# Angles ahead of parts, a wait for each scaling, and a panel behind the loop: a five-part reordering of a vision tower's prelude

## The chip, the cores and the metric

The kernel runs on the 8 cores of one Trainium2 chip. Each core has 4 of the 32 images; no core talks to another. The metric is the device time of the slowest core in microseconds. "Step" below is one of the 16 steps of the token loop, counted from 0.

## The reference

One layer of a vision transformer, in float32:

- tokens: for each image a diagonal state space layer makes a kernel of 128 tokens x 1024 positions: `K = sum over 64 states of Wc * exp(dt * Lambda * pos)`, with complex `Wc = W * (exp(dtL) - 1) * conj-reciprocal((exp(1024 dtL) - 1) * Lambda)`; real part. A class token is put ahead of the 128.
- attention with 32 heads of 32, 8 key and value heads, rotary embedding, causal mask, softmax, on the layer-normalised tokens, and the residual.
- a linear layer whose 1024 x 1024 weights are a sum of four matrices of +1 and -1, each row of each scaled by its own step width (`alphas`): `W_q = sum(alphas * bases)`; again on layer-normalised tokens, and the residual.

## The kernel before, in words

The instructions of each engine are written out by hand, in order, with a semaphore for each dependence; the engines are TensorE, VectorE, ScalarE, GpSimd, and SP, which only issues DMAs. Nothing is planned by a scheduler: what stands first in an engine's list runs first. `prelude` is the part before attention, `transformer` the rest.

**Angles and magnitudes.** The exponential of the position is split into three factors: 1024 positions are 16 (A) x 8 (C) x 8 (D). For each factor there is a table of angles (in turns), reduced to half a turn by adding and subtracting a large number, then a sine and a cosine on ScalarE, and a magnitude (an exponential, `mag`). VectorE makes the angles of D and C, GpSimd those of A (L374, 128x2048), which VectorE rounds (L590) and GpSimd reduces (L381). `turns` is the angle of one step. VectorE then works out `Wc` from the angles `y` and puts it together with W as `U`.

**Weights of the last layer.** `alphas` are split by VectorE into three bf16 parts (L566 to L572). GpSimd multiplies the parts with a mask to selection matrices `pick` (L368: first for chunks 0 and 1, then for 2 to 7), TensorE multiplies these with the bases (L699; eight chunks of 96 matmuls, six ahead of the token loop, two behind steps 2 and 5), ScalarE copies the result out of PSUM (`copy_weights`, L447), and SP stores each pair of chunks to DRAM.

**The token loop.** 16 steps of 8 tokens (`STEPS`). In each step GpSimd makes two products, B2 = C2 x D2 and G2 = U2 x A2 (L416, L417), VectorE makes G1 = U x A1 and B1 = C1 x D1 (L681, L682) and adds G1 and G2 (L685), TensorE multiplies B and G (32 matmuls, L719), ScalarE evicts the tokens (L493), and SP stores them to DRAM in `x_tok`. Three buffers (`DEEP`) let GpSimd and VectorE run ahead of TensorE: step i waits until step i - 3 is multiplied. The tables A1 and A2 are scaled by their magnitudes in quarters, the first ahead of the loop, the others in steps 1, 4 and 7 (`A_QUARTERS`): A2 on GpSimd (L394), A1 on VectorE (L654), which counts `a1_scaled`.

**Rows.** The stored tokens are read back as rows of 1024 in quarters (`load_quarter`, behind the steps in `ROWS_AFTER`; the queue order is SP's list), normalised, transposed by TensorE (L738; later tiles in `transformer`, L1345), and split into a high and a low part, for matmuls in three passes. In the loop ScalarE takes the sums and squares of a tile of rows (L507, L515) and the variance (L518), GpSimd the power -1/2 (`norm_parts`, L406), ScalarE normalises (L524). The last such tile is read in step 11 and normalised behind the loop; the class token is the first. The rows of the last quarter are read when the last steps are stored, and normalised by VectorE.

**Panels.** The weights of attention come in panels of 256 columns, 1 MB, each split into a high part (ScalarE) and a low part (a subtraction of 128x2048). In the loop two panels are loaded: the key panel 1, its high part behind step 5, and its low part on VectorE ahead of step 9 (L668, `SECOND_LOW_AFTER`, counts `key_low`); and panel 0, whose low part GpSimd makes behind the loop (L422), once `key_low` is there. SP's loads of panels 2 and 3 wait for that. The first matmuls behind the loop (`ck`, `kp`) are those of the key panel.

Of the kernel before, what the change touches and what calls it, by code (L numbers as in the profile page):

```python
# [8 lines left out]
F32 = mybir.dt.float32  # L9
F32R = mybir.dt.float32r  # L10
BF16 = mybir.dt.bfloat16
ALU = mybir.AluOpType
# [17 lines left out]
NA, NC, ND = 16, 8, 8  # L30
# [10 lines left out]
NPARTS = 3  # L41
# [60 lines left out]
def prelude(nc, mem, io, block, scope):  # L102
# [13 lines left out]
    before = lambda i, lag: [t for t, first in enumerate(START) if min(first + lag, STEPS) == i]  # L116
    PANEL_AFTER = (0, 1)
    SPLIT_AFTER = (9, 5)
    SECOND_LOW_AFTER = 9
    CHUNK_AFTER = {2: LATE, 5: LATE + 1}  # L120
    STORE_AFTER = {1: 2, 6: 3}
    ROWS_AFTER = {4: 0, 9: 1, 12: 2}
    A_QUARTERS = {1: 1, 4: 2, 7: 3}
    with ExitStack() as ctx:
# [12 lines left out]
        turns = sb("turns", [P, H])  # L137
# [22 lines left out]
        w1, w2 = early(1, 12 * H, H * NB), early(0, 0, H * NB)  # L160
# [187 lines left out]
        @block.gpsimd  # L348
        def _(pool):
            G_ = nc.gpsimd  # L350

            def load_bases(c):

                need(pool, wf_ready, c - NBASE + 1)
                pool.dma_start(base[c % NBASE][:], io["bases"][:, PER * c:PER * (c + 1)]).then_inc(
                    base_loaded[c % NBASE], 16)

            G_.memset(mem["minus_half"][:], -0.5).then_inc(half_ready, 1)
            for c in range(NBASE):
                load_bases(c)  # L360
            pool.wait_ge(half_ready, 1)

            v = alpha_part[:].rearrange("p b r -> p (b r)")

            def make_pick(chunks):
                cols = slice(NPARTS * PER * chunks.start, NPARTS * PER * chunks.stop)
                shape = [P, cols.stop - cols.start, OB]
                G_.tensor_tensor(pick[:, cols], deltab[:].unsqueeze(1).broadcast_to(shape),  # L368
                                 v[:, cols].unsqueeze(2).broadcast_to(shape), ALU.mult).then_inc(pick_ready, 1)

            pool.wait_ge(parts_ready, 1)
            make_pick(range(0, 2))
            pool.wait_ge(turns_ready, 1)
            G_.tensor_tensor(grid(A2, NA), *outer(turns[:], "A"), ALU.mult).then_inc(a_phase, 1)  # L374

            pool.wait_ge(a_round, 1)
            make_pick(range(2, CHUNKS))
            load_bases(NBASE)

            pool.wait_ge(c_phase, 2)  # L380
            G_.tensor_tensor(A2, A2, whole[:, 0:SZ["A"]], ALU.subtract).then_inc(a_reduced, 1)  # L381
            load_bases(NBASE + 1)

            pool.wait_ge(mag_ready, 1)
            for k, t in enumerate((C1, C2)):
                pool.wait_ge(c_sin, k + 1)
# [12 lines left out]

            pool.wait_ge(u_ready, 1)  # L400

            def norm_parts(i):
                for t in before(i, RSTD):
                    r = tile_rows(t)
                    pool.wait_ge(var_ready, t + 1)
                    G_.tensor_tensor(rstd[r], var[r], mem["minus_half"][r], ALU.pow).then_inc(rstd_ready, 1)  # L406

            for i in range(STEPS):
                norm_parts(i)
                if i in A_QUARTERS:  # L410
                    scale_a2(A_QUARTERS[i])

                need(pool, multiplied, i - DEEP + 1)
                if i % (STEPS // A_CUTS) == 0:
                    pool.wait_ge(a2_scaled, i // (STEPS // A_CUTS) + 1)
                G_.tensor_tensor(b_view(B2[i % DEEP]), *b_product(C2, D2, i), ALU.mult).then_inc(b2_ready, 1)  # L416
                G_.tensor_tensor(g_view(G2[i % DEEP]), *g_product(U2, A2, i), ALU.mult).then_inc(g2_ready, 1)  # L417
            norm_parts(STEPS)

            pool.wait_ge(mem["split_high"], 2)  # L420
            pool.wait_ge(key_low, 1)
            G_.tensor_tensor(mem["w0"][:, 1].rearrange("p i n -> p (i n)"), mem["stage"][0][:],  # L422
                             mem["w0"][:, 0].rearrange("p i n -> p (i n)").bitcast(F32),
                             ALU.subtract).then_inc(mem["split_low"], 2)

        @block.scalar
        def _(act):
# [13 lines left out]
            def copy_weights(n):  # L441
                p = n // 2
                act.wait_ge(wf_ready, n + 1)
                if n % 2 == 0:

                    need(act, wf_stored[p % 2], 16 * (p // 2))
                nc.scalar.activation(wfs[p % 2][:, :, P * (n % 2):P * (n % 2) + P], pW[min(n, LATE) % 2 if n < LATE else 1][:],  # L447
                                     ACT.Copy).then_inc(wf_copied, 1)
# [7 lines left out]
            magnitudes("A")  # L456

            copy_weights(0)
            copy_weights(1)
            act.wait_ge(y_phase, 1)  # L460
            nc.scalar.activation(sin_y, phase_y[:], ACT.Sin, scale=TURN).then_inc(y_sin, 1)
            act.wait_ge(y_sin, 1)
            nc.scalar.activation(half2, two(sin_y[:, 2 * H:4 * H]), ACT.Square).then_inc(half2_ready, 1)
            act.wait_ge(d_phase, 1)
            nc.scalar.activation(D1a[:], D2, ACT.Abs).then_inc(d_abs, 1)
            act.wait_ge(c_phase, 2)
# [71 lines left out]
        def _(dve):  # L538
            n = [0]

            def link(ins):
                n[0] += 1
                ins.then_inc(chain, 1)
                dve.wait_ge(chain, n[0])
# [17 lines left out]
                e = slice(E0[name], E0[name] + NEXP[name])  # L562
                last = V.tensor_scalar(eshift[:, e], exps[:, e], g[:, k + 1:k + 2], None, ALU.add)
            last.then_inc(a_ready, 1)
            dve.wait_ge(alpha_loaded, 32)
            V.tensor_copy(deltab[:], delta[:])  # L566
            for k in range(NPARTS):
                last = V.tensor_copy(alpha_part[:, :, k], alpha[k][:])
                if k + 1 < NPARTS:
                    link(last)  # L570
                    link(V.tensor_tensor(alpha[k + 1][:], alpha[k][:], alpha_part[:, :, k], ALU.subtract))
            last.then_inc(parts_ready, 1)  # L572
            dve.wait_ge(a_ready, 1)
            V.tensor_scalar(turns[:], a[:, 1, :], 1.0 / TWO_PI, None, ALU.mult).then_inc(turns_ready, 1)
            turns_p = pG[:, 0:H]
# [4 lines left out]
            link(V.tensor_scalar(k_d, pD[:], MAGIC, MAGIC, ALU.add, ALU.subtract))  # L580
            V.tensor_tensor(D2, pD[:], k_d, ALU.subtract).then_inc(d_phase, 1)

            dve.wait_ge(z_ready, 1)
            yv = pU[:].rearrange("p (s r h) -> p s r h", s=2, r=2)
            V.tensor_scalar(yv[:, 0], z[:, :, 1, :], 1.0 / TWO_PI, None, ALU.mult)
# [73 lines left out]
            def low_parts(t):  # L659
                for half in range(2):  # L660
                    dve.wait_ge(high_ready, 2 * t + half + 1)
                    high, low, source = tile_parts(t, half)
                    V.tensor_tensor(low, source, high.bitcast(F32), ALU.subtract).then_inc(low_ready, 1)

            for i in range(STEPS):
                if i == SECOND_LOW_AFTER:
                    dve.wait_ge(mem["split_high"], 1)
                    V.tensor_tensor(mem["w1"][:, 1].rearrange("p i n -> p (i n)"), mem["stage"][1][:],  # L668
                                    mem["w1"][:, 0].rearrange("p i n -> p (i n)").bitcast(F32),
                                    ALU.subtract).then_inc(key_low, 1)  # L670
                if i == LOW_AFTER:
                    low_parts(0)
                u = i % DEEP

                need(dve, multiplied, i - DEEP + 1)
                need(dve, g_ready, i)
                if i in A_QUARTERS:
                    scale_a1(A_QUARTERS[i])
                if i % (STEPS // A_CUTS) == 0:
                    dve.wait_ge(a1_scaled, i // (STEPS // A_CUTS) + 1)  # L680
                V.tensor_tensor(g_view(pG[:]), *g_product(pU[:], A1, i), ALU.mult).then_inc(g1_ready, 1)  # L681
                V.tensor_tensor(b_view(B1[u]), *b_product(C1, pD, i), ALU.mult).then_inc(b1_ready, 1)  # L682
                dve.wait_ge(g1_ready, i + 1)
                dve.wait_ge(g2_ready, i + 1)
                V.tensor_tensor(G[u], pG[:], G2[u], ALU.add).then_inc(g_ready, 1)  # L685
            low_parts(1)
            mem["low_of_last_rows"] = lambda: low_parts(2)

# [821 lines left out]
```

## Time and profile before

| | us |
|---|---|
| median of 3 runs | 321.69 (320.96 to 322.05) |
| the profiled execution | 321.24 |
| its span, core 7 (slowest) | 319.4 |
| spans of the cores 0 to 7 | 318.8, 318.6, 316.4, 318.6, 317.7, 317.4, 319.4, 319.4 |
| granted TensorE clock, mean of the cores 0 to 7 | 0.925, 0.930, 0.930, 0.929, 0.940, 0.930, 0.936, 0.929 |
| TensorE matmul busy | 265.2 (83%) |
| VectorE busy | 209.9 (66%) |
| ScalarE busy | 163.9 (51%) |
| GpSimd busy | 158.3 (50%) |

The span runs from the first to the last instruction of a core; the time of an execution is some 1.8 us longer than the span of its slowest core. Busy shares are means over the whole: TensorE is the busiest in attention and the last layer, GpSimd and VectorE up to 85 us. A granted clock of 1.00 is 2.4 GHz, 0.50 is 1.2 GHz. The prelude ends and attention begins at about 88 to 98 us.

### The profile page before, as it was taken

To read this page: it belongs to the slowest core of one execution; us is meant where nothing else is said; L and a number is where in the kernel's file an instruction comes from. 1 tells how busy PE (TensorE), PEld (TensorE's weight loads), DVE (VectorE), ACT (ScalarE), POOL (GpSimd) and SP (SyncE) were. 2 spreads that over 40 slices of the span, in tenths; PEclk is the share of its full clock that TensorE was granted. 3 is DMA by queue.
4 is the path that set the end of the run, shared out by engine and by line. 5 is a ranking of instruction groups with operands and counts; after the bars stand their busy time and mean duration, and the time that the engine had idled before them with its cause. 6 is when DMAs were issued, how large, how long until landed. Compare 5 with 4: busy or idle time off the path is not lost.

```text
span 319.4 us, 7667 instructions; the slowest of 8 cores (316.4 to 319.4 us)
## 1 busy us (share of the span) xinstructions
PE 265.2 (83%) x3084; PEld 237.9 (74%) x3084; DVE 209.9 (66%) x371; ACT 163.9 (51%) x446; POOL 158.3 (50%) x129
## 2 busy tenths in 40 slices
PE   0347539557599999999999699999999989999996
PEld 0347438557498988997876367877887879999995
DVE  1899978999757744376949778796897654321111
ACT  2899807185725120037868867877987624300000
POOL 3568999979740375840595994000010437660000
PEclk9985557787999999999999989999999999999999
DMA  5956998764666672403133033000000040511111
GB/s 117 381 210 207 336 279 238 230 231 111 134 173 193 187 222 119 133 0 103 40 123 133 0 132 134 2 2 0 3 3 0 2 131 2 181 38 49 45 40 51
DMA packets 17203, 37.66 MB, mean 118 GB/s; under 512 B 9840, under 2 KB 12432, under 8 KB 13840
## 3 DMA queue, kind: packets, MB, share of 16 engines
q1 hardware_dynamic: 15872, 28.76, 30.2%
q0 software_dynamic: 1152, 8.39, 7.4%
q8 instruction: 25, 0.41, 0.5%
q14 instruction: 10, 0.08, 0.1%
q10 hardware_dynamic: 144, 0.02, 0.1%
HBM read 24.57 MB, written 8.40 MB: 103 GB/s over the span
## 4 chain that ended last, share of the span: by engine, by line
PE 59%; POOL 17%; DVE 9%; issue 5%; DMA 5%; ACT 4%; SPq 0%; DVEq 0%; POOLq 0%; ACTq 0%
PE pI L1311 32%; PE pS L1311 14%; POOL work L416 5%; POOL work L417 4%; PE pT L1416 4%; DMA p_delta<-in_delta 3%; PE pS L1405 2%; PE pO L1433 2%; ACT pr L1139 2%; PE pW L719 2%; POOL after_queries L1053 2%; POOL C L387 1%; DMA xn<-x_tok 1%; PE pI L1345 1%; POOL phase L394 1%
## 5 line engine op out<-in xcount | busy, mean ns | idle before, releaser
L1139 ACT ACTIVATE pr<-pr,top 128x128 f32<-128x128 f32 x128 | 49.5, 394 | 25.2 <-DVE top L1257 25.2
L1311 PE MATMUL pI<-w,th 128*128 128x256 f32 x208 | 39.2, 288 | 1.3 <-DVE x L1296 1.2
L699 PE MATMUL pW<-pick,base 128*128 128x32 bf16 x768 | 21.6, 187 | 21.8 <-POOL pick L368 17.6
L719 PE MATMUL pW<-work 128*64 128x64 f32 x512 | 23.6, 260 | 18.7 <-DVE work L685 9.5
L699 PEld LDWEIGHTS pW<-pick,base 128*128 128x128 bf16 x768 | 21.0, 103 | 22.4 <-POOL pick L368 17.7
L719 PEld LDWEIGHTS pW<-work 128*64 128x64 f32 x512 | 21.4, 171 | 20.6 <-issue 13.9
L1296 DVE TENSOR_TENSOR x<-pI,x 128x256 f32<-128x256 f32 x37 | 15.5, 420 | 31.3 <-PE pI L1311 31.3
L1091 POOL TENSOR_TENSOR rs<-rs,rope 128x512 f32<-128x512 f32 x10 | 18.7, 1874 | 31.4 <-DVE rs L1205 20.4
L1311 PEld LDWEIGHTS pI<-w,th 128*128 128x128 f32 x208 | 32.3, 191 | 2.5 <-DVE x L1296 1.5
L1151 ACT ACTIVATE pt<-pT 128x512 f32<-128x512 f32 x32 | 18.9, 592 | 20.7 <-PE pT L1416 14.5
L1311 PE MATMUL pI<-w,tl 128*128 128x256 f32 x104 | 29.4, 282 | 0.0
L1311 PE MATMUL pI<-wh,th 128*128 128x256 f32 x96 | 28.5, 297 | 0.0
L1311 PE MATMUL pI<-wl,th 128*128 128x256 f32 x96 | 27.3, 284 | 0.0
L1311 PE MATMUL pI<-wh,tl 128*128 128x256 f32 x96 | 27.2, 284 | 0.0
L1139 ACT ACTIVATION_READ_ACCUMULATOR pr<-pr,top 128x1 f32 x128 | 24.7, 193 | 0.0
L1253 DVE TENSOR_TENSOR pr<-pS,mask 128x512 f32<-128x512 f32 x32 | 21.6, 674 | 3.5 <-PE pS L1405 3.5
L1080 POOL COPY last_tokens<-rec 128x512 f32<-128x512 f32 x8 | 6.8, 852 | 34.1 <-DVE rec L1265 34.1
L1257 DVE TENSOR_REDUCE top<-pr 128x4 f32<-128x516 f32 x32 | 22.1, 691 | 1.1
L1416 PE MATMUL pT<-ident,pr 128*128 128x128 f32 x128 | 20.1, 281 | 2.7 <-ACT pt L1151 2.6
L1311 PEld LDWEIGHTS pI<-wh,th 128*128 128x128 f32 x96 | 18.5, 193 | 4.2 <-issue 4.2
L1311 PE MATMUL pI<-th,w 128*128 128x512 f32 x64 | 20.8, 397 | 0.0
L1311 PEld LDWEIGHTS pI<-w,tl 128*128 128x128 f32 x104 | 19.8, 191 | 0.0
(243 smaller groups left out, 774.7 us busy)
## 6 DMA issues: line engine op xcount, KB each, us to landing
stage<-in_panels SPq DMA_DIRECT2D x10, 1024.0 KB, 5.0
base<-in_bases POOLq DMA_DIRECT2D x8, 1024.0 KB, 9.7
wf<-wfs SPq DMA_DIRECT2D x4, 1024.0 KB, 6.3
stage<-wf SPq DMA_DIRECT2D x4, 1024.0 KB, 5.4
x<-x_tok SPq DMA_DIRECT2D x4, 512.0 KB, 9.1
out_tokens<-x SPq DMA_DIRECT2D x16, 128.0 KB, 2.3
x_tok<-xk SPq DMA_DIRECT2D x10, 128.0 KB, 3.7
wfs<-x_tok SPq DMA_DIRECT2D x2, 512.0 KB, 4.6
```

The costliest lines, as they stand in the source:

```text
L416: G_.tensor_tensor(b_view(B2[i % DEEP]), *b_product(C2, D2, i), ALU.mult).then_inc(b2_ready, 1)
L417: G_.tensor_tensor(g_view(G2[i % DEEP]), *g_product(U2, A2, i), ALU.mult).then_inc(g2_ready, 1)
L699: last = nc.tensor.matmul(pW[n % 2 if n < LATE else 1][:, i, OB * b:OB * (b + 1)], base[n % NBASE][:, b, P * i:P * (i + 1)], pick[:, NPART ...
L719: last = nc.tensor.matmul(pK[i % 2][64 * r:64 * r + NB * NA, q * NBT:(q + 1) * NBT], G[u][:, h * NB * NA:(h + 1) * NB * NA], b[u][:, h * N ...
L1091: nc.gpsimd.tensor_tensor(both(rs[r % 2][:]), both(rs[r % 2][:]), sin, ALU.mult).then_inc(sin_done, 1)
L1139: last = nc.scalar.activation(v, v, ACT.Exp, scale=-1.0, bias=top[par][:, 4 * j + m:4 * j + m + 1], accum_out=sums[par][:, 4 * j + m:4 * j ...
L1151: nc.scalar.activation(pt[j][:], pT[:], ACT.Copy).then_inc(pt_copied, 1)
L1253: V_.tensor_tensor(v, four(pS[j]), mask[:].unsqueeze(1).broadcast_to([P, 4, T]), ALU.add).then_inc(masked, 1)
L1257: V_.tensor_reduce(tops(top[par], j), with_zero(pr[par], j), AX.X, ALU.min).then_inc(top_ready, 1)
L1296: V_.tensor_tensor(res, bank[:, 0:PW], res, ALU.add).then_inc(item_taken, 1)
L1311: last = nc.tensor.matmul(out, lhs(a, i), rhs(b, i), start=(i == blocks.start and k == 0), stop=(i == blocks.stop - 1 and k == 2))
L1416: last = nc.tensor.transpose(pT[:, m * T:(m + 1) * T], pr[u % 2][:, c:c + T], ident[:])
```

## The change

- VectorE: the turns and the angles of D (`turns`, `pD`, `k_d`, `D2`) stand ahead of the three parts of the step widths, not behind them.
- GpSimd: the angles of A stand ahead of the first selection matrix.
- ScalarE: the copy of chunk 1 stands behind the sines and the square of `y`, not ahead of them.
- GpSimd: in steps 1, 4 and 7, between the scaling of A2 and the products of the step, a wait until VectorE has scaled A1's quarter.
- VectorE: the low part of the key panel stands behind the token loop, ahead of the low parts of the rows, not ahead of step 9.

```
--- before.py
+++ after.py
@@ -116,7 +116,6 @@
     before = lambda i, lag: [t for t, first in enumerate(START) if min(first + lag, STEPS) == i]
     PANEL_AFTER = (0, 1)
     SPLIT_AFTER = (9, 5)
-    SECOND_LOW_AFTER = 9
     CHUNK_AFTER = {2: LATE, 5: LATE + 1}
     STORE_AFTER = {1: 2, 6: 3}
     ROWS_AFTER = {4: 0, 9: 1, 12: 2}
@@ -368,11 +367,10 @@
                 G_.tensor_tensor(pick[:, cols], deltab[:].unsqueeze(1).broadcast_to(shape),
                                  v[:, cols].unsqueeze(2).broadcast_to(shape), ALU.mult).then_inc(pick_ready, 1)
 
+            pool.wait_ge(turns_ready, 1)
+            G_.tensor_tensor(grid(A2, NA), *outer(turns[:], "A"), ALU.mult).then_inc(a_phase, 1)
             pool.wait_ge(parts_ready, 1)
             make_pick(range(0, 2))
-            pool.wait_ge(turns_ready, 1)
-            G_.tensor_tensor(grid(A2, NA), *outer(turns[:], "A"), ALU.mult).then_inc(a_phase, 1)
-
             pool.wait_ge(a_round, 1)
             make_pick(range(2, CHUNKS))
             load_bases(NBASE)
@@ -409,6 +407,8 @@
                 norm_parts(i)
                 if i in A_QUARTERS:
                     scale_a2(A_QUARTERS[i])
+
+                    pool.wait_ge(a1_scaled, A_QUARTERS[i] + 1)
 
                 need(pool, multiplied, i - DEEP + 1)
                 if i % (STEPS // A_CUTS) == 0:
@@ -456,11 +456,11 @@
             magnitudes("A")
 
             copy_weights(0)
-            copy_weights(1)
             act.wait_ge(y_phase, 1)
             nc.scalar.activation(sin_y, phase_y[:], ACT.Sin, scale=TURN).then_inc(y_sin, 1)
             act.wait_ge(y_sin, 1)
             nc.scalar.activation(half2, two(sin_y[:, 2 * H:4 * H]), ACT.Square).then_inc(half2_ready, 1)
+            copy_weights(1)
             act.wait_ge(d_phase, 1)
             nc.scalar.activation(D1a[:], D2, ACT.Abs).then_inc(d_abs, 1)
             act.wait_ge(c_phase, 2)
@@ -562,6 +562,16 @@
                 e = slice(E0[name], E0[name] + NEXP[name])
                 last = V.tensor_scalar(eshift[:, e], exps[:, e], g[:, k + 1:k + 2], None, ALU.add)
             last.then_inc(a_ready, 1)
+            dve.wait_ge(a_ready, 1)
+            V.tensor_scalar(turns[:], a[:, 1, :], 1.0 / TWO_PI, None, ALU.mult).then_inc(turns_ready, 1)
+            turns_p = pG[:, 0:H]
+            link(V.tensor_scalar(turns_p, a[:, 1, :], 1.0 / TWO_PI, None, ALU.mult))
+
+            k_d, k_y = whole[:, 2048:3072], whole[:, 3072:3584]
+            link(V.tensor_tensor(grid(pD[:], ND), *outer(turns_p, "D"), ALU.mult))
+            link(V.tensor_scalar(k_d, pD[:], MAGIC, MAGIC, ALU.add, ALU.subtract))
+            V.tensor_tensor(D2, pD[:], k_d, ALU.subtract).then_inc(d_phase, 1)
+
             dve.wait_ge(alpha_loaded, 32)
             V.tensor_copy(deltab[:], delta[:])
             for k in range(NPARTS):
@@ -570,16 +580,6 @@
                     link(last)
                     link(V.tensor_tensor(alpha[k + 1][:], alpha[k][:], alpha_part[:, :, k], ALU.subtract))
             last.then_inc(parts_ready, 1)
-            dve.wait_ge(a_ready, 1)
-            V.tensor_scalar(turns[:], a[:, 1, :], 1.0 / TWO_PI, None, ALU.mult).then_inc(turns_ready, 1)
-            turns_p = pG[:, 0:H]
-            link(V.tensor_scalar(turns_p, a[:, 1, :], 1.0 / TWO_PI, None, ALU.mult))
-
-            k_d, k_y = whole[:, 2048:3072], whole[:, 3072:3584]
-            link(V.tensor_tensor(grid(pD[:], ND), *outer(turns_p, "D"), ALU.mult))
-            link(V.tensor_scalar(k_d, pD[:], MAGIC, MAGIC, ALU.add, ALU.subtract))
-            V.tensor_tensor(D2, pD[:], k_d, ALU.subtract).then_inc(d_phase, 1)
-
             dve.wait_ge(z_ready, 1)
             yv = pU[:].rearrange("p (s r h) -> p s r h", s=2, r=2)
             V.tensor_scalar(yv[:, 0], z[:, :, 1, :], 1.0 / TWO_PI, None, ALU.mult)
@@ -663,11 +663,6 @@
                     V.tensor_tensor(low, source, high.bitcast(F32), ALU.subtract).then_inc(low_ready, 1)
 
             for i in range(STEPS):
-                if i == SECOND_LOW_AFTER:
-                    dve.wait_ge(mem["split_high"], 1)
-                    V.tensor_tensor(mem["w1"][:, 1].rearrange("p i n -> p (i n)"), mem["stage"][1][:],
-                                    mem["w1"][:, 0].rearrange("p i n -> p (i n)").bitcast(F32),
-                                    ALU.subtract).then_inc(key_low, 1)
                 if i == LOW_AFTER:
                     low_parts(0)
                 u = i % DEEP
@@ -683,6 +678,10 @@
                 dve.wait_ge(g1_ready, i + 1)
                 dve.wait_ge(g2_ready, i + 1)
                 V.tensor_tensor(G[u], pG[:], G2[u], ALU.add).then_inc(g_ready, 1)
+            dve.wait_ge(mem["split_high"], 1)
+            V.tensor_tensor(mem["w1"][:, 1].rearrange("p i n -> p (i n)"), mem["stage"][1][:],
+                            mem["w1"][:, 0].rearrange("p i n -> p (i n)").bitcast(F32),
+                            ALU.subtract).then_inc(key_low, 1)
             low_parts(1)
             mem["low_of_last_rows"] = lambda: low_parts(2)
```

## Rows read from the trace of the kernel before

**Rows 1.** The chain that ended last, 8 to 100 us: start, us, what.
```profile
25.16 1.24 POOL phase L381
...
58.12 2.01 issue
...
65.72 1.07 POOL work L416
...
73.03 1.99 PE pW L719 x32
```

**Rows 2.** Timeline, TensorE: start, us, instruction [idle before, releaser].
```profile
13.00 5.30 PE L699 MATMUL pW<-pick,base 128*128 128x32 bf16 x192 [13.00 <-POOL pick L368]
...
98.64 1.09 PE L1345 MATMUL pI<-ident,xn 128*128 128x128 f32 x8 [0.40 <-DVE xn L1194]
```

**Rows 3.** Timeline, VectorE.
```profile
10.12 0.18 DVE L566 CAST p_deltab<-p_delta 128x32 bf16<-128x32 f32 x1 [0.51 <-DMA p_delta<-in_delta]
...
43.03 0.95 DVE L654 TENSOR_TENSOR A<-A,mag 128x512 f32<-128x512 f32 x1
...
59.23 4.95 DVE L654 TENSOR_TENSOR A<-A,mag 128x512 f32<-128x512 f32 x1
...
67.88 3.10 DVE L668 TENSOR_TENSOR w<-stage,w 128x2048 fp32r<-128x2048 f32 x1
...
84.23 0.69 DVE L685 TENSOR_TENSOR work<-pG,work 128x512 f32<-128x512 f32 x1
```

**Rows 4.** Timeline, GpSimd.
```profile
11.48 1.47 POOL L368 TENSOR_TENSOR pick<-p_deltab,alpha_part 128x768 bf16<-128x768 bf16 x1 [7.87 <-DVE alpha_part L568]
...
43.39 1.51 POOL L416 TENSOR_TENSOR work<-C,phase 128x512 f32<-128x512 f32 x1
...
62.59 1.05 POOL L417 TENSOR_TENSOR work<-U,phase 128x512 f32<-128x512 f32 x1
...
68.79 3.10 POOL L417 TENSOR_TENSOR work<-U,phase 128x512 f32<-128x512 f32 x1
...
82.24 1.06 POOL L417 TENSOR_TENSOR work<-U,phase 128x512 f32<-128x512 f32 x1
85.53 0.55 POOL L406 TENSOR_TENSOR p_rstd<-p_var,minus_half 128x1 f32<-128x1 f32 x1 [2.23 <-ACT p_var L518]
```

**Rows 5.** Timeline, ScalarE.
```profile
19.53 1.94 ACT L447 ACTIVATE wfs<-pW 128x1024 f32<-128x1024 f32 x2
...
22.78 0.63 ACT L461 ACTIVATE stage<-phase_y 128x512 f32<-128x512 f32 x1
...
75.04 0.38 ACT L493 ACTIVATE last_tokens<-pW 128x256 f32<-128x256 f32 x1 [3.29 <-PE pW L719]
...
81.28 1.06 ACT L507 ACTIVATE D1a<-wfs 128x1024 f32<-128x1024 f32 x1 [2.05 <-DMA wfs<-x_tok]
```

**Rows 6.** Timeline, SP's DMA queue.
```profile
67.28 1.28 SPq L314 DMA_DIRECT2D wf<-wfs  x1
...
75.97 0.39 SPq L99 DMA_DIRECT2D wfs<-x_tok  x1
```

**Rows 7.** Timeline, VectorE, a panel's low half later on.
```profile
103.83 2.28 DVE L1230 TENSOR_TENSOR wl<-stage,wh 128x2048 fp32r<-128x2048 f32 x1
```

**Rows 8.** Windows, core 7: us, busy by engine, granted clock, DMA.
```profile
82.00:86.00 4.00, 1.62 (x48) 1.40 (x45) 3.90 (x7) 3.66 (x11) 1.77 (x3) 1.00 0.48 73
```

**Rows 9.** Windows, core 6.
```profile
82.00:86.00 4.00, 1.36 (x36) 1.28 (x38) 3.36 (x6) 3.58 (x11) 1.31 (x3) 0.89 0.45 48
86.00:90.00 4.00, 4.00 (x43) 3.88 (x42) 1.07 (x2) 3.01 (x6) 4.00 (x2) 0.50 0.82 212
```

**Rows 10.** The chain that ended last on core 6.
```profile
87.77 1.90 PE pW L738 x8
89.67 3.89 PE pI L1311 x24
93.56 2.87 PE pS L1311 x24
```

More of the change, by code:

```diff
@@ L118, in prelude @@
     SPLIT_AFTER = (9, 5)
-    SECOND_LOW_AFTER = 9
     CHUNK_AFTER = {2: LATE, 5: LATE + 1}
@@ L369, in make_pick @@
                                  v[:, cols].unsqueeze(2).broadcast_to(shape), ALU.mult).then_inc(pick_ready, 1)
+            pool.wait_ge(turns_ready, 1)
+            G_.tensor_tensor(grid(A2, NA), *outer(turns[:], "A"), ALU.mult).then_inc(a_phase, 1)
             pool.wait_ge(parts_ready, 1)
             make_pick(range(0, 2))
-            pool.wait_ge(turns_ready, 1)
-            G_.tensor_tensor(grid(A2, NA), *outer(turns[:], "A"), ALU.mult).then_inc(a_phase, 1)
             pool.wait_ge(a_round, 1)
@@ L411, in _ @@
                     scale_a2(A_QUARTERS[i])
+                    pool.wait_ge(a1_scaled, A_QUARTERS[i] + 1)
                 need(pool, multiplied, i - DEEP + 1)
@@ L458, in _ @@
             copy_weights(0)
-            copy_weights(1)
             act.wait_ge(y_phase, 1)
@@ L463, in _ @@
             nc.scalar.activation(half2, two(sin_y[:, 2 * H:4 * H]), ACT.Square).then_inc(half2_ready, 1)
+            copy_weights(1)
             act.wait_ge(d_phase, 1)
@@ L564, in _ @@
             last.then_inc(a_ready, 1)
+            dve.wait_ge(a_ready, 1)
+            V.tensor_scalar(turns[:], a[:, 1, :], 1.0 / TWO_PI, None, ALU.mult).then_inc(turns_ready, 1)
+            turns_p = pG[:, 0:H]
+            link(V.tensor_scalar(turns_p, a[:, 1, :], 1.0 / TWO_PI, None, ALU.mult))
+            k_d, k_y = whole[:, 2048:3072], whole[:, 3072:3584]
+            link(V.tensor_tensor(grid(pD[:], ND), *outer(turns_p, "D"), ALU.mult))
+            link(V.tensor_scalar(k_d, pD[:], MAGIC, MAGIC, ALU.add, ALU.subtract))
+            V.tensor_tensor(D2, pD[:], k_d, ALU.subtract).then_inc(d_phase, 1)
             dve.wait_ge(alpha_loaded, 32)
@@ L572, in _ @@
             last.then_inc(parts_ready, 1)
-            dve.wait_ge(a_ready, 1)
-            V.tensor_scalar(turns[:], a[:, 1, :], 1.0 / TWO_PI, None, ALU.mult).then_inc(turns_ready, 1)
-            turns_p = pG[:, 0:H]
-            link(V.tensor_scalar(turns_p, a[:, 1, :], 1.0 / TWO_PI, None, ALU.mult))
-            k_d, k_y = whole[:, 2048:3072], whole[:, 3072:3584]
-            link(V.tensor_tensor(grid(pD[:], ND), *outer(turns_p, "D"), ALU.mult))
-            link(V.tensor_scalar(k_d, pD[:], MAGIC, MAGIC, ALU.add, ALU.subtract))
-            V.tensor_tensor(D2, pD[:], k_d, ALU.subtract).then_inc(d_phase, 1)
             dve.wait_ge(z_ready, 1)
@@ L665, in _ @@
             for i in range(STEPS):
[L666 to L670, printed above, removed]
                 if i == LOW_AFTER:
@@ L685, in _ @@
                 V.tensor_tensor(G[u], pG[:], G2[u], ALU.add).then_inc(g_ready, 1)
+            dve.wait_ge(mem["split_high"], 1)
+            V.tensor_tensor(mem["w1"][:, 1].rearrange("p i n -> p (i n)"), mem["stage"][1][:],
+                            mem["w1"][:, 0].rearrange("p i n -> p (i n)").bitcast(F32),
+                            ALU.subtract).then_inc(key_low, 1)
             low_parts(1)
```

## The prediction

> **What bounds the kernel now.** I read the spans of all cores first: 316.4 to 319.4 us, both dies level, so this is an undisturbed execution, and core 7, the slowest, can be read alone. Then the chain that ended last, stage by stage, then the timelines of VectorE, GpSimd, ScalarE and the DMA queue over the first 100 us, because every edit lies there.
>
> In the chain [rows 1] GpSimd takes over at 25.16 us (reduction of the A angles) and keeps it, through the scalings and the token loop, nearly without a gap. At 58.12 us TensorE, in the middle of step 5's matmuls, issues nothing for 2.01 us; from there TensorE sets the order until step 6 is multiplied, and GpSimd starts step 9 at 65.72. From 65.72 to 84.9 VectorE and GpSimd pace the loop together at 2.0 us a step. What ends the loop is a round trip: the last tokens are stored, read back as rows, normalised, and transposed at 98.64 [rows 2]. Behind 98.64 TensorE is nearly always busy to the end, so what the first 98.64 us lose or gain should come out at the end one for one, if nothing else moves.
>
> **The start: D angles and A angles ahead.** VectorE idles 0.51 us at 10.12 for the alphas [rows 3]. The D angles now fill that hole, and the rest of VectorE's list comes about 0.45 us earlier, the C angles with it, so GpSimd's reduction starts at some 24.7 instead of 25.16. GpSimd makes the A angles while VectorE makes those of D; the parts of the step widths are there only at about 15.0 (the first selection matrix followed them at 11.48 [rows 4]), so that matrix (1.47 us) runs 15.1 to 16.6, and TensorE's first two chunks (5.30 us from 13.00 [rows 2]) end at 22.0. The copy of chunk 0 can still start at 19.53, where ScalarE's exponentials end [rows 5]. The copy of chunk 1 is what would now be late, and it is moved behind the sines of y: the same 0.97 us in another place, and as the sines started at 22.78 behind both copies [rows 5], they start at 21.8 and the copy at about 22.8, 0.8 us after chunk 1 is ready. The store of the first weights goes 2.4 us later to SP's queue, where nothing is behind it until chunk 3 is copied. Were the 0.8 us gone, each microsecond more would delay ScalarE's sines of C and A, which GpSimd waits for. Gain at the start of the loop: 0.45 us, bounds 0 and 0.51.
>
> **GpSimd waits for each scaling of A1.** The three waits stand between the scaling of A2 and the B2 product of steps 1, 4 and 7. Queued behind them are both of GpSimd's products, and the sum on VectorE and the matmuls of the step wait for these. In step 1 VectorE's scaling runs 43.03 to 43.98 [rows 3] while GpSimd's product beside it takes 1.51 us [rows 4] instead of 1.07 [rows 1]: the two already exclude each other there. With the wait the product starts at 44.05 and ends at 45.1 instead of 44.9: 0.2 us lost, and the same in step 4. These 0.4 us eat the 0.45 us of the start. In step 7 it is different: VectorE's scaling takes 4.95 us [rows 3], from 59.23 to 64.18, because GpSimd's instructions follow each other without a gap until 63.64 [rows 4] and VectorE doesn't get in. With the wait it is done at 60.1, 4.1 us earlier, and GpSimd's steps 7 and 8 end 0.65 us later, at 64.3. But step 9 may start only when step 6 is multiplied (65.65), and TensorE gets there by its own chain. So I cost the third wait at nothing on the path in either direction; its cover is that wait of 2.1 us on GpSimd. Without the cover it would be between -4.1 (VectorE alone pacing) and +0.65.
>
> The Trainium skill (SBUF — State Buffer, "Who interferes with whom") says that a VectorE instruction with two SBUF inputs and a GpSimd instruction that reads SBUF exclude each other, and that the second to issue waits for the first one to finish. By that rule the scaling of step 7 would have run as soon as GpSimd's scaling of A2 was over, in under 0.9 us, and the third wait would only cost; the row with 4.95 us [rows 3] does not agree, the second waited through four more instructions. The sum is the same by both, as step 9 waits for TensorE.
>
> **The low key panel behind the loop.** It is taken out between steps 8 and 9, where VectorE spends 3.10 us on it [rows 3] and GpSimd's product beside it takes 3.10 instead of 1.05 [rows 4]. GpSimd from 65.72: its last product ended at 83.30 [rows 4]; minus 2.05 us for the block and minus 0.64 us for its idle time ahead of step 12 (step 9 was multiplied late, at 73.03, with TensorE at half clock for 1.99 us [rows 1]; that gap closes), so it ends at 80.6. VectorE's last sum was 84.23 to 84.91 [rows 3]; now it ends at about 81.35, 3.55 us earlier.
>
> The evictions move as well. Step 9 was evicted at 75.04 [rows 5], its store and the load of the rows of quarter 1 (75.97 [rows 6]) followed. Now step 9 is multiplied at about 70.3 and evicted at 71.7; the load also waits for the last weight store, issued at 67.28 [rows 6], so it goes out between 72.3 and 73.2 and ScalarE, which idled 2.05 us until 81.28 for it [rows 5], can start at 77.9 to 78.5: 2.8 to 3.3 us earlier. The variance for the last normalisation is then there at 82.1 to 82.7.
>
> Here the moved work comes back. The subtraction needs about 2.28 us when nothing disturbs it (the same shape at 103.83 [rows 7]), that is 81.35 to 83.6. GpSimd's power for rstd (0.55 us [rows 4]) reads SBUF too and is wanted at 82.1 to 82.7, in the middle. Bounds: if it gets in at once, the path gains 2.8 us or more; if it stands as GpSimd's product stood at 68.79 [rows 4], it ends at 84.15. Before, it ended at 86.09 (85.53 + 0.56). I take the second, as that row is the same pair of engines and the same subtraction: **the normalisation of the last rows, the last evictions and the round trip behind them come 1.9 us earlier.** The low parts of the rows of quarter 0 stand behind the panel too, on VectorE; the transposes that need their place in PSUM wait for ScalarE until 85.8, 2.2 us after the panel. GpSimd's own subtraction of panel 0, which waits for the key panel and has SP's next panel loads behind it, starts right after rstd, so 1.9 us earlier too. The panel is wanted by TensorE at 87: hidden.
>
> **What the clock may take back.** TensorE idles more at the loop's end in the new order: steps 14 and 15 still wait for ScalarE, and behind step 15 there are now some 1.9 us until the rows are normalised. Core 7 kept the full clock there (1.00, which is 2.4 GHz [rows 8]); core 6, a little less busy in the same stretch, fell to 0.50 (1.2 GHz) at 86 [rows 9], and its 8 transposes took 1.90 and the next 24 matmuls 3.89 us [rows 10], against 1.09 for 8 transposes [rows 2] and 2.87 for 24 matmuls [rows 10]. That is 1.8 us. The matmuls of the key panel on core 7 end 0.4 us before the transposes at 98.64 [rows 2], so if core 7 falls too, the path through TensorE gains only 1.9 - 1.8 + 0.4 = 0.5 us. Bounds 0.5 and 1.9; some cores already pay for the low clock, some would start to, and the slowest decides: I take the middle, 1.2 us.
>
> **Sum.** Start +/-0 (0.45 won, 0.4 lost, and TensorE's pause behind it), third wait 0, key panel and clock -1.2. The profiled execution took 321.24 us (span 319.4 and 1.8 around it), so 320.0; it lies 0.45 below the median of the runs, 321.69, so the median to expect is 320.5 us.
>
> **Rivals.**
> Rstd isn't held up: the subtraction starts later than I think or the power slips in ahead of it. All of 2.8 to 3.3 us arrive, less what the clock takes: 321.7 - 2.8 = 318.9. For it: half a microsecond decides the order. Against it: the block at 68.79 [rows 4]. Chance 0.14.
> The gain is hidden anyway: the rows of quarter 1 don't come earlier, because the load stays behind the weight store or the transfer takes longer in a busier queue (bound: issue at 75.97 as now), or the clock falls on every core. Between 0 and -0.5: 321.5. For it: core 6's clock [rows 9] and a weight store ahead of the load [rows 6]. Against: nothing else holds the load after 73. Chance 0.24.
> The other side: TensorE falls to 1.2 GHz behind step 15 and stays there through both parts of the key panel's matmuls, not only the first 24. Two more groups of 24 at 3.89 instead of 2.87 and 8 transposes at 1.90 instead of 1.09 cost 2.8 us more: +2.3, so 324.0. It decides once more than the first 24 matmuls and a good half of the next run low. Against it: core 6 was back behind the first 24 [rows 10]. With a longer pause inside step 5 it is the one way to slower that I see. Chance 0.10.
> My own forecast (rstd held up, the clock lost on some cores) has 0.52; its own range is 319.6 to 321.3. About 0.3% (1.0 us) is what this measurement tells from no change. Faster by more: 0.14, 0.38 of my own case, 0.05 of the hidden one: 0.57. Slower by more: the third rival and 0.01 of the second, 0.11. Within: 0.32. The range for 8 in 10 goes from the first rival to just above no change: 318.7 to 321.9.
>
> **What would show it in the changed kernel.** VectorE without the gap at 10 us; GpSimd's reduction at about 24.7; the scaling of step 7 under 1 us; GpSimd's step 9 still near 65.6, behind TensorE; no product of 3.1 us on GpSimd; VectorE's last sum ending near 81.4, then the panel for about 2.3 us, and rstd on GpSimd longer than 0.55 us or later than its variance; the round trip ending in transposes near 97 on the cores with full clock. Wrong would be: step 9 much earlier or later than 65.7 (then TensorE's pause moved), the ScalarE read of the rows still at 81, or a granted clock of 0.5 beyond 90.

## The result, and the profile after

The changed kernel takes 319.81 us (median of 20 runs, 317.55 to 341.38) against 321.88 (20 runs, 320.96 to 322.69). The ratio is 0.9928, 95% interval 0.9909 to 0.9948: faster by 2.3 us by the ratio, 2.1 by the medians. Runs in which one die ran longer at a lower clock are left out of the ratio; the 341.38 is one of them.

The profiled execution took 317.55 us. Spans of its cores (us, mean granted clock):

```profile
core 0: 312.9 us, clock 0.950
core 1: 311.1 us, clock 0.951
core 2: 315.6 us, clock 0.951
...
die 0 (median of its cores): 313.9 us, clock 0.951
die 1 (median of its cores): 313.3 us, clock 0.948
```

Core 2 is the slowest, with 315.6; the mean of the eight spans is 313.5, where it was 318.3. This pair flatters the change: the profiled execution of the changed kernel is the fastest of its 20. Over the 17 runs that the ratio uses, the mean core took 315.1 us and the slowest 317.8; the kernel before, in its runs beside the experiments, took 318.0 to 318.3 on the mean core and 319.9 to 320.3 on the slowest. So the mean core gained some 3 us and the slowest some 2.3.

Core 2 is also ahead of core 7 before by its start: its first exponential runs at 5.77 us (6.99 there), and GpSimd's first product of the loop starts at 38.17:

```profile
38.17 1.32 POOL L416 TENSOR_TENSOR work<-C,phase 128x512 f32<-128x512 f32 x1 [0.17 <-POOL phase L392]
```

On core 7 before that was 39.88:

```profile
39.88 1.32 POOL L416 TENSOR_TENSOR work<-C,phase 128x512 f32<-128x512 f32 x1 [0.17 <-POOL phase L394]
```

So 1.7 us of every difference below between these two cores are there before the loop begins, 1.2 of them from the landing of a load. From the last transposes to the end of the core it is 219.0 to 221.3 us on all cores before and after, so what the first 98 us gain does arrive at the end.

VectorE on core 2 (start, us, instruction), to be laid beside [rows 3]:

```profile
57.95 0.88 DVE L654 TENSOR_TENSOR A<-A,mag 128x512 f32<-128x512 f32 x1
...
78.72 0.69 DVE L680 TENSOR_TENSOR work<-pG,work 128x512 f32<-128x512 f32 x1
79.33 2.28 DVE L682 TENSOR_TENSOR w<-stage,w 128x2048 fp32r<-128x2048 f32 x1
81.53 1.28 DVE L663 TENSOR_TENSOR tl<-pW,th 128x512 fp32r<-128x512 f32 x2
```

The scaling of step 7 takes 0.88 us, not 4.95. The last sum (L680) ends at 79.4, then come the panel (L682) and the low parts (L663). GpSimd on the same core, beside [rows 4] and [rows 1]:

```profile
23.45 4.54 POOL L379 TENSOR_TENSOR phase<-phase,work 128x2048 f32<-128x2048 f32 x1 [1.81 <-DVE C L600]
...
58.91 1.07 POOL L416 TENSOR_TENSOR work<-C,phase 128x512 f32<-128x512 f32 x1 [0.63 <-DVE A L654]
...
63.76 1.07 POOL L416 TENSOR_TENSOR work<-C,phase 128x512 f32<-128x512 f32 x1 [0.73 <-PE pW L718]
...
66.82 1.06 POOL L417 TENSOR_TENSOR work<-U,phase 128x512 f32<-128x512 f32 x1
...
77.55 1.07 POOL L417 TENSOR_TENSOR work<-U,phase 128x512 f32<-128x512 f32 x1
79.66 2.36 POOL L404 TENSOR_TENSOR p_rstd<-p_var,minus_half 128x1 f32<-128x1 f32 x1 [1.04 <-ACT p_var L518]
```

The reduction of the A angles starts at 23.45, no product takes 3.1 us, step 9 starts at 63.76, the last product ends at 78.6. Counted from the loop's start, step 9 is hardly earlier than before (25.6 us behind it, 25.8 on core 7 before). The power for rstd takes 2.36 us instead of 0.55: it stood from 79.66 until the panel's subtraction was through at 81.6. ScalarE and TensorE, beside [rows 5] and [rows 2]:

```profile
5.77 0.42 ACT L430 ACTIVATE dt<-logdt 128x256 f32<-128x256 f32 x1 [3.31 <-DMA logdt<-in_log_dt]
...
68.36 0.36 ACT L493 ACTIVATE last_tokens<-pW 128x256 f32<-128x256 f32 x1
...
75.41 1.06 ACT L507 ACTIVATE D1a<-wfs 128x1024 f32<-128x1024 f32 x1 [1.02 <-DMA wfs<-x_tok]
...
82.06 0.30 ACT L522 ACTIVATE p_bias<-p_mean,p_rstd 128x1 f32<-128x1 f32 x1 [2.21 <-POOL p_rstd L404]
```

```profile
15.34 5.16 PE L698 MATMUL pW<-pick,base 128*128 128x32 bf16 x192 [15.34 <-POOL pick L367]
...
83.68 1.97 PE L737 MATMUL pW<-ident,wfs 128*128 128x128 f32 x8 [1.71 <-ACT wfs L524]
...
95.34 1.03 PE L1344 MATMUL pI<-ident,xn 128*128 128x128 f32 x8
```

Step 9 is evicted at 68.4, ScalarE reads the rows of quarter 1 at 75.4, and the normalisation of the last rows waits 2.21 us for the power. The first selection matrix releases TensorE at 15.34, not at 13.00. The last transposes start at 95.34, 57.2 us behind the loop's start; on core 7 before it was 58.8. The granted clock by windows (us, busy of TensorE, loads, VectorE, ScalarE, GpSimd, clock, DMA), beside [rows 8, 9]:

```profile
78.00:82.00 4.00, 2.76 (x59) 2.46 (x54) 4.00 (x5) 1.82 (x5) 2.96 (x3) 0.72 0.65 156
82.00:86.00 4.00, 2.32 (x11) 2.32 (x12) 2.99 (x7) 2.99 (x6) 4.00 (x2) 0.50 0.43 103
86.00:90.00 4.00, 4.00 (x34) 4.00 (x33) 1.66 (x3) 0.28 (x1) 1.20 (x4) 0.93 0.67 194
```

TensorE fell to 1.2 GHz at the loop's end, and the 8 transposes of L737 took 1.97 us. The pause of 1.71 us for the held power is not what brought the clock down: behind a pause of 1.21 us the matmuls of step 15 had already taken 1.98 us, where those of step 14 took 1.15.

```profile
80.00 1.98 PE L718 MATMUL pW<-work 128*64 128x64 f32 x32 [1.21 <-ACT xk L493]
```

Core 0 of the same execution shows the other way it can go, GpSimd and then TensorE:

```profile
78.90 0.55 POOL L404 TENSOR_TENSOR p_rstd<-p_var,minus_half 128x1 f32<-128x1 f32 x1 [0.42 <-ACT p_var L518]
```

```profile
82.22 1.16 PE L737 MATMUL pW<-ident,wfs 128*128 128x128 f32 x8 [1.54 <-DVE tl L663]
...
92.58 1.04 PE L1344 MATMUL pI<-ident,xn 128*128 128x128 f32 x8
```

Here the variance came 0.3 us ahead of the panel's subtraction and the power ran in 0.55 us. But the transposes then waited 1.54 us for VectorE's low parts, which stand behind the panel. Six cores went this way, two (2 and 6) as core 2 did. From the loop's start to the last transposes the six took 53.8 to 55.3 us and the two 57.2 and 56.7: a held power costs these two 1.4 us or more against the six.

### The profile page after: what moved, and what is told of

Same layout as the page of the kernel before. It is cut to its first block, busy times and chain, and to the rows that moved or that the text cites. A ratio compares the mean times of both kernels' runs of the same rounds, so it can differ in the third digit from the quotient of the medians.

```text
span 315.6 us, 7668 instructions; the slowest of 8 cores (311.1 to 315.6 us)
## 1 busy us (share of the span) xinstructions
PE 264.8 (84%) x3084; PEld 237.9 (75%) x3084; DVE 205.7 (65%) x371; ACT 163.8 (52%) x446; POOL 157.3 (50%) x129
## 4 chain that ended last, share of the span: by engine, by line
PE 65%; POOL 10%; DVE 9%; ACT 6%; issue 5%; DMA 5%; SPq 0%; DVEq 0%; POOLq 0%; ACTq 0%
PE pI L1310 33%; PE pS L1310 16%; PE pT L1415 4%; PE pS L1404 2%; PE pO L1432 2%; PE pW L718 2%; ACT pr L1138 2%; PE pW L698 2%; POOL after_queries L1052 2%; DMA logdt<-in_log_dt 2%; DMA wfs<-x_tok 2%; POOL C L385 2%; DMA x_tok<-xk 1%; PE pI L1344 1%; POOL work L416 1%
## 5 line engine op out<-in xcount | busy, mean ns | idle before, releaser
L698 PE MATMUL pW<-pick,base 128*128 128x32 bf16 x768 | 20.9, 180 | 21.6 <-POOL pick L367 16.0
L698 PEld LDWEIGHTS pW<-pick,base 128*128 128x128 bf16 x768 | 20.2, 98 | 22.1 <-POOL pick L367 16.1
L1295 DVE TENSOR_TENSOR x<-pI,x 128x256 f32<-128x256 f32 x37 | 15.5, 419 | 31.3 <-PE pI L1310 31.3
L718 PE MATMUL pW<-work 128*64 128x64 f32 x512 | 22.8, 256 | 15.3 <-DVE work L680 8.2
```

Of the source, the lines that this page charges most:

```text
L698: last = nc.tensor.matmul(pW[n % 2 if n < LATE else 1][:, i, OB * b:OB * (b + 1)], base[n % NBASE][:, b, P * i:P * (i + 1)], pick[:, NPART ...
L718: last = nc.tensor.matmul(pK[i % 2][64 * r:64 * r + NB * NA, q * NBT:(q + 1) * NBT], G[u][:, h * NB * NA:(h + 1) * NB * NA], b[u][:, h * N ...
L1295: V_.tensor_tensor(res, bank[:, 0:PW], res, ALU.add).then_inc(item_taken, 1)
```

## The experiments

Ratios are to the kernel before on the same chip, each from five rounds; the changed kernel's is that of the result (20 runs). The others were taken in three batches on three chips, so two kernels of different batches are compared only through their ratios. "Long scalings" are the cores of the profiled execution on which VectorE's scaling of step 7 took over 1 us, "held powers" those on which the last power of the loop did. Each count is of the eight cores of one execution.

| kernel | ratio | 95% interval | long scalings | held powers |
|---|---|---|---|---|
| before | 1 | | 8 | 0 |
| changed | 0.9928 | 0.9909 to 0.9948 | 0 | 2 |
| start only | 0.9971 | 0.9952 to 0.9990 | 7 | 0 |
| three waits only | 0.9936 | 0.9912 to 0.9960 | 0 | 0 |
| wait of step 7 only | 0.9922 | 0.9892 to 0.9952 | 0 | 0 |
| key panel only | 1.0054 | 1.0027 to 1.0081 | 7 | 6 |
| changed, panel back in the loop | 0.9936 | 0.9913 to 0.9960 | 0 | 0 |
| changed, no waits | 0.9982 | 0.9958 to 1.0007 | 5 | 1 |
| changed, wait of step 7 only | 0.9926 | 0.9909 to 0.9944 | 0 | 3 |
| start and wait of step 7 | 0.9900 | 0.9855 to 0.9944 | 0 | 0 |
| changed, panel behind the power | 0.9939 | 0.9917 to 0.9962 | 0 | 0 |
| changed, low parts first | 0.9881 | 0.9847 to 0.9915 | 0 | 0 |
| the same again | 0.9853 | 0.9816 to 0.9891 | 0 | 0 |
| low parts first, wait of step 7 only | 0.9878 | 0.9823 to 0.9934 | 0 | 4 |

**Key panel only.** The kernel before and this edit of VectorE's list:

```
-                if i == SECOND_LOW_AFTER: (wait split_high; subtraction, counts key_low)
...
+            dve.wait_ge(mem["split_high"], 1)
+            V.tensor_tensor(mem["w1"][:, 1]..., mem["stage"][1][:], ..., ALU.subtract).then_inc(key_low, 1)
             low_parts(1)
```

> The kernel before with the key panel's low half behind the loop, nothing else. If the panel is what brought the time: no product of 3.1 us on GpSimd, steps 9 to 12 on GpSimd in about 6.7 us instead of 9.4, its last product 2.5 to 3 us earlier, and a ratio of 0.991 to 0.996. If the wait in step 7 is needed for it (VectorE 5 us in the scaling of step 7, and so late for steps 7 and 8), the loop gains under 1.5 us and the ratio is 0.997 or more. On cores where GpSimd's last power is wanted while the subtraction runs, the power should take 1 to 2.4 us.

It is 1.7 us slower. VectorE and GpSimd on core 1, its slowest:

```profile
59.41 7.00 DVE L654 TENSOR_TENSOR A<-A,mag 128x512 f32<-128x512 f32 x1
...
84.69 2.28 DVE L682 TENSOR_TENSOR w<-stage,w 128x2048 fp32r<-128x2048 f32 x1
```

```profile
84.74 2.64 POOL L406 TENSOR_TENSOR p_rstd<-p_var,minus_half 128x1 f32<-128x1 f32 x1 [0.77 <-ACT p_var L518]
```

The scaling took 7.00 us, one step longer than in [rows 3], and VectorE was late for steps 7 to 9. On the mean core the loop did get shorter: from GpSimd's first product to VectorE's last sum it took 42.8 us instead of 44.7. On core 1 it took 44.7. Then the power collided with the panel on six cores, and of the 2.0 us only 0.2 were left at the last transposes of the mean core (58.4 us behind the loop's start, 58.6 before); on core 1 they came at 61.9. The edit that I took for the main part costs time alone.

**Three waits only.** The kernel before with, in GpSimd's list, behind `scale_a2(A_QUARTERS[i])`:

```
+                    pool.wait_ge(a1_scaled, A_QUARTERS[i] + 1)
```

> The kernel before with the three waits of GpSimd alone. If they are worth nothing on the path (my prediction): the scaling of step 7 under 1 us, steps 1 and 4 0.2 us longer each, ratio 0.999 to 1.003. If the blocked VectorE was what made TensorE late at step 6 and after (rival): GpSimd's step 9 comes 1 us or more earlier relative to step 4 than before, on all cores, and the ratio is 0.994 to 0.997.

The rival had the time right, and more: 2.1 us faster. VectorE on core 7, whose loop started 0.3 us later than core 7's before:

```profile
59.93 0.88 DVE L656 TENSOR_TENSOR A<-A,mag 128x512 f32<-128x512 f32 x1
...
65.12 0.69 DVE L687 TENSOR_TENSOR work<-pG,work 128x512 f32<-128x512 f32 x1
...
82.46 0.69 DVE L687 TENSOR_TENSOR work<-pG,work 128x512 f32<-128x512 f32 x1
```

The sum of step 8 starts at 65.12 (67.27 before), and the last one ends at 83.15 (84.92 [rows 3]), 1.8 us earlier, with the panel still in the loop. So it is on the mean core: from the loop's start to the end of VectorE's sum of step 8 it is 25.7 us instead of 27.8, and to the end of the last sum 42.7 instead of 44.7. The rival's sign was met only in part. GpSimd's step 9 comes 12.6 to 12.8 us behind step 4 on all cores, before 12.8 to 15.5; but that is 1 us or more on six cores only, and the wait itself starts step 4 later. Counted from the loop's start, step 9 came at 24.8 to 25.0 us instead of 24.2 to 26.8, on the mean core 0.5 us earlier. The gain is made behind it, where VectorE is no longer late.

**Wait of step 7 only.**

```
+                    if i == 7:
+                        pool.wait_ge(a1_scaled, A_QUARTERS[i] + 1)
```

> The kernel before with GpSimd's wait in step 7 and nothing else. The three waits alone gave a ratio of 0.9936. If it is the long scaling of step 7 that they take away, this one gives the same or 0.001 less (0.992 to 0.9945), with the scaling of step 7 under 1 us on all cores and steps 1 and 4 as before. If the waits of steps 1 and 4 do something of their own (rival), part of the gain is missing: 0.995 or more.

One wait does it all, within the intervals; those of steps 1 and 4 start GpSimd's product 0.66 us later each, of which 0.45 comes back, as the product then takes 1.07 us and not 1.51.

**Start only.** The kernel before with D ahead of the parts, A ahead of the first selection matrix, and the copy of chunk 1 behind the sines.

> The kernel before with the new order at the start alone (D ahead of the parts, A ahead of the first selection matrix, copy of chunk 1 behind the sines). If VectorE's wait for the alphas is what it saves: from the first exponential to GpSimd's reduction of the A angles 17.7 us on each core instead of 17.9 to 20.3, so the step 0 0.3 to 2.6 us earlier by core. Whether that reaches the end: by my prediction TensorE's pause in step 5 swallows it (ratio 0.998 to 1.001); if it is passed on, 0.996 to 0.998.

From the first exponential to the reduction of the A angles it is 17.7 us on every core, as in the changed kernel; before it was 17.9 to 20.3. The hole for the alphas that I read on core 7 (0.51 us) is 2.68 us on core 5 of the same execution:

```profile
9.57 0.18 DVE L566 CAST p_deltab<-p_delta 128x32 bf16<-128x32 f32 x1 [2.68 <-DMA p_delta<-in_delta]
```

It is passed on, but not whole: 0.9 us. Before, the alphas' landing made the cores start the loop nearly together (38.9 to 40.4); now the landing of `log_dt` sets it (first exponential at 4.5 to 7.1 in the changed kernel, the loop 32.4 us behind it on every core) and they start at 36.9 to 39.5. The slowest core gains least, and the time follows it. Whether that is why the runs of the changed kernel spread over more than the 1.7 us of before is not shown: the start alone spreads over 2.6 us, and the three waits alone, with the old start, over 3.3 in the runs of their ratio.

Something else differs from core to core and is not explained here: TensorE stops, mostly around its steps 3 to 7, for up to 3.7 us while nothing that the profile shows holds it, as in [rows 1] at 58.12, in every kernel that was run. On core 6 of the low parts first (below), the slowest of its execution, two such pauses take 2.77 and 1.44 us, and from the loop's start to the last sum it is 42.6 us; on five cores of that execution it is 40.5.

**Panel back in the loop, and no waits**, both from the changed kernel: the first edit reversed, or the `wait_ge` line taken out.

> The changed kernel with the key panel's low half back ahead of step 9, so start and waits alone. If the panel is the main part: 0.5 us or less of the gain is left on top of what start and waits give alone, ratio 0.997 to 1.000, block of 3.1 us back. If the three parts need each other (start and waits give the loop's first half, the panel the second): GpSimd's step 9 is as early as in the changed kernel (12.6 us behind step 4), and its last product 2 to 3 us later than there.

> The changed kernel without the three waits (start and key panel only). Two runs so far say that the key panel's move gains nothing while VectorE can be kept out in step 7. Then: the scaling of step 7 takes 2.9 to 7 us on most cores, and the ratio is 0.999 to 1.004. If the start alone shifts the race so that VectorE gets in, the scaling is short and the ratio is 0.992 to 0.996 as with the waits.

Start and waits without the panel's move give the same ratio as with it: at the slowest core the move is worth nothing that the intervals of 0.2% could show, though it shortens steps 9 to 12 on GpSimd from 8.7 to 6.7 us. The ratio, 0.9936, is neither branch of what I expected: the panel's move is not the main part, and the last product is 2.0 us later than in the changed kernel (16.9 instead of 14.9 us behind step 9) at no cost in time. Without the waits nearly all is gone, as expected by then; 0.9982 is a little below the 0.999 to 1.004 that I gave.

**Wait of step 7 only, panel moved or not.**

> The changed kernel with GpSimd's wait only in step 7. The waits of steps 1 and 4 should cost 0.2 us each on every core: GpSimd's product of step 4 ends 0.4 us earlier behind step 0 than with three waits, its last product 0.4 us earlier too if GpSimd is what paces the loop, ratio 0.001 below the changed kernel's. Rival: without them VectorE loses the race for the port in step 1 or 4 on some core, and its scaling takes 2 us or more there.

> The changed kernel with the key panel back in the loop and the wait only in step 7. If the key panel's move adds nothing at the slowest core, this stands where the changed kernel stands or a little below: 0.990 to 0.993. If the move adds what its shorter loop promises, this is at 0.994 or above.

Neither differs from its partner with three waits beyond the intervals, so the 0.4 us of the two other waits do not show in the time; and without these waits VectorE still got in at once in steps 1 and 4 on all cores. The second, 0.9900, moves nothing behind the loop and is not behind the changed kernel.

**Panel behind the power.** The changed kernel with one line ahead of the panel's subtraction:

```
+            dve.wait_ge(rstd_ready, 3)
```

> The changed kernel, but VectorE's subtraction for the key panel waits until GpSimd's last power is done; the low parts stay behind it. It takes away the collision alone. Where the power came first anyway nothing changes (transposes still about 1.1 us behind the normalisation), where it was held up 1.8 us are won. If the collision sets the slowest core: ratio 0.988 to 0.991. If the clock at the loop's end does: 0.992 to 0.995.

The collision is gone and the time is not better. The panel and the low parts start later, the transposes start 1.5 us behind the normalisation on all cores, and on six of eight they then take 1.94 us: the clock has fallen. From the end of the normalisation to the last transposes it is 11.9 to 14.6 us here, 11.3 to 12.9 in the changed kernel. Taking away the collision alone moves the wait to the low parts.

**Low parts first.** The changed kernel with two steps of VectorE exchanged:

```
+            low_parts(1)
             dve.wait_ge(mem["split_high"], 1)
             V.tensor_tensor(mem["w1"][:, 1]..., mem["stage"][1][:], ..., ALU.subtract).then_inc(key_low, 1)
-            low_parts(1)
```

> The changed kernel with the low parts of the rows of quarter 0 ahead of the key panel's low half, both still behind the loop. If the collision of that subtraction with GpSimd's last power decides the slowest core of most executions, and the transposes wait 1.1 us for the low parts on the others: the power takes 0.55 us on all cores, the transposes start within 0.1 us of the end of the normalisation, and the ratio to the kernel before is 0.985 to 0.990 with a narrower spread of the runs. If something else makes the spread (TensorE's clock, the pauses of its issue), the ratio stays at 0.991 to 0.995.

3.8 us faster than before. Core 6, its slowest, VectorE, GpSimd and TensorE:

```profile
82.18 1.28 DVE L663 TENSOR_TENSOR tl<-pW,th 128x512 fp32r<-128x512 f32 x2
83.37 2.28 DVE L683 TENSOR_TENSOR w<-stage,w 128x2048 fp32r<-128x2048 f32 x1
```

```profile
82.58 0.55 POOL L404 TENSOR_TENSOR p_rstd<-p_var,minus_half 128x1 f32<-128x1 f32 x1 [1.12 <-ACT p_var L518]
```

```profile
84.83 1.66 PE L737 MATMUL pW<-ident,wfs 128*128 128x128 f32 x8
...
95.75 1.04 PE L1344 MATMUL pI<-ident,xn 128*128 128x128 f32 x8
```

The power runs in 0.55 us beside the low parts, which have one input in PSUM, and the transposes start 0.1 us after the normalisation, even at the lower clock. The low parts are wanted first and now come first, and the panel's subtraction starts 1.2 us later than it would have done, behind the power. The narrower spread that I expected did not come: the runs of the ratio lie between 316.35 and 320.46.

> The kernel of the low parts first once more, beside the three others on one chip: 0.985 to 0.991 if the first ratio of 0.9881 was no chance; 0.991 to 0.994, the changed kernel's, if it was.

> The kernel of the low parts first, with the wait only in step 7. GpSimd paces the loop, so 0.4 us less than the kernel of the low parts first if nothing else moves: 0.985 to 0.989. If TensorE's pauses and the transfers set the pace of the first nine steps, no difference to it.

The repetition gives 0.9853, 0.9816 to 0.9891, which does not meet the changed kernel's 0.9909 to 0.9948; so the first was no chance. With the wait of step 7 alone it is the same within the interval, and its trace shows what the order does not secure. On core 5, the slowest, VectorE and GpSimd:

```profile
81.01 2.28 DVE L684 TENSOR_TENSOR w<-stage,w 128x2048 fp32r<-128x2048 f32 x1
```

```profile
81.01 2.70 POOL L404 TENSOR_TENSOR p_rstd<-p_var,minus_half 128x1 f32<-128x1 f32 x1 [1.90 <-ACT p_var L519]
```

The variance came later behind the loop here, the panel got in first, and the collision is back on four cores: from the loop's start to their last transposes it is 57.8 to 58.4 us, on the other four 53.5 to 56.3. Low parts first gives the power 1.2 us more to slip in; it doesn't order the two.

## Why the prediction was right, and where it was not

Direction and range held (faster; 318.7 to 321.9 against 319.81). The forecast of 1.2 us was half of what came, and its working had the gain in the wrong edit: all of the 1.2 us stood on the key panel's move, which is worth nothing with the waits and costs 1.7 us alone, and most of what came is from a wait costed at nothing. That direction and range held all the same is luck.

- **Wait in step 7, costed at nothing: this is the step that failed.** I let it hide behind GpSimd's wait for TensorE at step 9. That covers GpSimd, not VectorE: VectorE came out of the scaling 4 us late, won back about half of it by the sum of step 8 (2.2 us late on the mean core), needs 2.0 us a step like GpSimd, and has no slack to win back the rest, so the tail of the loop carried it (2.0 us at the last sum). Measured alone: 2.1 to 2.5 us. I had the bound of -4.1 for "VectorE alone pacing" and had seen that its last sum, not GpSimd's last product, ends the loop; putting the two together was what was missing.
- **Key panel, costed at -1.2 with the clock.** Its first half, the shorter loop, was right: no block, and from GpSimd's step 9 to VectorE's last sum 15.6 us, as worked out (65.72 to 81.35); on core 2 it ended at 79.4 because step 9 started at 63.76, in a loop that began 1.7 us earlier. The mechanism behind the loop was right on two cores: the power held up on core 2 (2.36 us) and the transposes at 1.2 GHz (1.97 us). But on the other six it was the first rival, the power slipping in ahead of the subtraction, and there a term is missing: the low parts behind the panel, which I had covered by ScalarE until 85.8, let the transposes start 0.9 to 1.4 us behind the normalisation. Net worth of the move with the waits in place: none that shows; alone: +1.7 us.
- **Start, costed at 0.45 and swallowed.** Measured 0.9 at the slowest core. The term was read on one core; the hole is a DMA's landing and differs by core, 0.3 to 2.7 us in the same execution. TensorE's pause in step 5 did not swallow it.
- **Waits of steps 1 and 4, costed at 0.4.** GpSimd's B2 product of step 4 ends 13.3 us behind the start of step 0 with them and 12.8 without, so the size was right; in the time it doesn't show.
- **Rivals.** Slower through the clock: not seen, core 2's clock was 0.93 from 86 to 90. Hidden gain: the rows of quarter 1 did come early, 5.6 us on the mean core.

The Trainium skill's sentence (SBUF — State Buffer, "Who interferes with whom") that the second to issue blocks until the first finishes fits the power (2.36 us on core 2, against a subtraction that had started 0.3 us earlier) and the old panel in the loop (3.10 us for GpSimd's product [rows 4]). For the scaling of step 7 it does not: VectorE stood through up to six of GpSimd's instructions that were issued after it. Here the measurement decides, below.

Not settled: why GpSimd gets in again and again in step 7 and not in steps 1 and 4. VectorE asks 0.31 to 0.33 us before GpSimd's scaling of A2 ends in step 7 and 0.33 to 0.40 us before in the other two. The traces hold one clue: on the 5 cores where VectorE got in at once in step 7, GpSimd had stood idle for 1.1 to 2.2 us ahead of step 6, waiting for TensorE, and on the 27 others it had not. I tried nothing on it.

## What to carry to other kernels

When a stall on one engine seems covered because another waits anyway, ask whether the stalled engine has slack afterwards; if it works without idle time to the end of the stage, the delay stays. Work moved out of a loop lands in front of something: list what is queued behind it and what the other engine wants in those microseconds, and put first what is wanted first. Moving an instruction in its list only shifts when it meets one of another engine; only a wait keeps the two apart. Read a hole that a DMA ends on every core before it is priced, since the time is the slowest core's.

## What the runs showed of the hardware

- VectorE's scaling of step 7 (two inputs in SBUF, against GpSimd's products, which read SBUF too) took 0.87 or 0.88, 2.91, 4.95 to 4.97 or 7.00 us on the 32 cores of the four profiled executions without the waits (5, 5, 19 and 3 times). The steps between are 2.04 us, one loop step of GpSimd. On the 27 cores where it did not get in at once, it got in exactly where GpSimd next paused between two steps, waiting for TensorE: ahead of step 8 (2.91 us), 9 (4.95) or 10 (7.00), even when the pause was under 0.1 us. More than three steps were not possible here: with three buffers GpSimd's step 10 waits until step 7 is multiplied, and that needs the sum behind the scaling. On core 7 before, GpSimd's instructions follow each other until 63.64 and the scaling ends at 64.18. In steps 1 and 4 the same instruction got in as soon as GpSimd's scaling of A2 was over, in 32 of 32, and GpSimd's next product stood for it (1.51 us instead of 1.06).
- GpSimd's power on 128x1 takes 0.55 us; on the 16 cores where it was wanted just after VectorE's subtraction of 128x2048 had started (0.0 to 1.4 us) it took 1.28 to 2.70 us, and ended 0.4 us behind it every time.
- ScalarE's first exponential, which waits for the first load, started between 4.3 and 8.1 us, different on each core and in each execution. In the changed kernel the loop starts 32.4 us behind it on all eight cores.
